# Packed context values for a latent attention, a quantiser of one operation less, and another order for the last three batches' tail

## The chip, the cores and the metric

One Trainium2 chip, eight cores, each with the same program on its own eighth of the batches: no data passes between cores. The metric is the device time of one launch in microseconds, that of the slowest core. The engines are PE (TensorE: matmuls and transposes), ACT (ScalarE), DVE (VectorE), POOL (GpSimd) and SP, whose queue issues the DMAs. Results of matmuls land in eight PSUM banks, numbered 0 to 7, each 128 rows of 512 fp32 numbers.

## The reference

64 batches of 128 tokens with 128 channels go through four layers, each an attention over a context of 77 rows and a feed-forward part. The change lies in layer 3 and in the end of layer 2:

```python
# L2 feed-forward: a mixture, 2 shared and 16 routed experts, 4 chosen for each token
up_s = einsum('th,seh->tse', xt, shared_up);  up_r = einsum('th,reh->tre', xt, routed_up)
act = gelu(up_r, approximate=False) * gate[:, :, None]
# L3 attention: the context beside the tokens is key and value
x = layernorm(ctx, gm, bm);  lat = layernorm(tokens, gl, bl)
q = lat @ Wq;  kv_input = concatenate([x, lat], axis=1)      # 77 + 128 = 205 rows
k = kv_input @ Wk;  v = kv_input @ Wv                        # 16 heads of 64
out = softmax(q k^T * SCALE) v;  tokens += out @ Wo
# L3 feed-forward, with a 4-bit quantisation by blocks of 16
def fp4_quant_dequant(x):
    scale = max(|block|) / 6.0;  xn = block / scale
    return _GRID[searchsorted(_MID, |xn|)] * sign(xn) * scale
gate = fp4(x) @ fp4(w_gate).T;  y = fp4(x) @ fp4(w_up).T     # 352 wide
h = silu(gate) * y;  tokens += fp4(h) @ fp4(w_down).T
```

## The kernel before

**Stages.** A core holds 8 batches `b` of 128 tokens in SBUF and runs eight phases: attention, experts, attention, experts, `tanh_attention` (phase 4), `mixture` (phase 5), the latent attention (phase 6, `attention` with layer 3) and `quantised` (phase 7, the feed-forward of layer 3). Each engine has an instruction list of its own, and all of them come from the same loop over `order_of_steps` (L1931): a phase has heads (work before its first step) and steps. Engines meet at semaphores alone, so an engine that waits holds everything behind it in its list.

**The latent attention.** A batch takes four steps, one for each group of four heads: step i is batch i // 4, group i % 4, for i below 32, and three more steps run the pipeline out. PE's part of a step (`tensor_step` L349): the scores of the next group (the mask's row L269, then four products of 64x205, L275), the transposes of the probabilities (`turn_probs` L297, in two parts: 77 context rows to bank 2, 128 token rows to bank 3), and the value product, four pairs of matmuls (context rows L324, token rows L325). DVE takes the maximum of a group's scores (L656), its negative (L665), the reciprocal (L561) and the normalisation (L564). ACT takes the exponential (L485) and copies the turned probabilities (L454, L460) and the products (L472) out of PSUM.

**Projections** of a batch go into free slots of the steps of the batch before. `TURNS` names them, `AT` gives each its slot (group, slot): `out` is the output product (L237) of an earlier batch, `k` and `q` the keys and queries (L219, L223), `xt` the turned tokens (L209), `vx` the values of the 128 token rows (L228) and `vc` those of the 77 context rows (L226). `vc` and `vx` have two halves of 512 columns, so a batch has two products [77x512], each copied out by ACT (L421), and two [128x512] (L423). They use banks 6 and 7 by turns; `take(pe, bank)` makes PE wait until the phase before has released a bank.

**The mixture** runs in heads and steps of its own: a batch is turned (`turn_x` L1363), routed (L1367), multiplied up (`product_up` L1377), gated on DVE (L1486), turned (L1390) and multiplied down (L1400). Its first heads stand between steps of the tanh attention's end, where DVE adds that attention's last outputs (`part_y` L933). Its last step is a `product_down` alone.

**The guest.** Phase 7 has few steps of its own: most of it is a guest in the steps of phase 6. For a batch: statistics of the tokens (L1814, L1816), variance and root on POOL (L1833, L1835), NORMED (L1818), a quantisation in ten operations (`Quantiser.step`, L1585 to L1605, tile `part_xq`), XT (a transpose, L1850), GATE and UP (L1852, L1857: 352 columns each), TANH on ACT (L1873), SILU and H on DVE (L1820, L1822), a second quantisation (`part_hq`), HT (L1860), Y (L1863), ADDED (L1824). Batch b starts at step 4b + 8; the tables `vector_at`, `tensor_at`, `scalar_at` and `pool_at` give each operation of each batch its step and the gap within it:

```python
    VECTOR_AT = {STATS: (0, 5), MOMENTS: (0, 5), NORMED: (1, 0), QX: (1, 0), QX + 1: (1, 1), ...
                 SILU: (5, 0), H: (5, 1), QH: (5, 2), ...
    def vector_gap(dve, i, gap):
        for b in range(NB):
            for op, at in vector_at[b].items():
                if at == (i - start(b), gap):
                    vector_op(dve, b, op)
```

So DVE has STATS and MOMENTS of guest batch b in the last gap of step 4b + 8, and the first gap of step 4b + 9 holds SILU of batch b - 1 and NORMED and QX of batch b; within a gap the lower batch comes first. The operations of a batch form a chain of one semaphore, each waiting for the one before it. UP waits for SILU, since both use bank 5 in most batches; the scores of the next step stand behind UP in PE's list.

**SP** loads inputs, loads the layer's weights `w6` into `w2` once phase 2 is done, and at the end stores the output in four parts of two batches (L2078).

## Time and profile before

| | us |
|---|---|
| median of 3 runs | 774.91 (774.05 to 775.34) |
| the profiled execution's own time | 770.51 |
| its span, slowest core (core 0) | 768.9 |
| spans of the other cores | 767.2 to 768.8 |
| busy on core 0: PE | 702.4 (91% of the span) |
| DVE | 483.0 (63%) |
| ACT | 384.7 (50%) |
| POOL | 132.6 (17%) |

The span runs from the first to the last instruction of a core; the time of the execution holds 1.6 us more around it. In the trace, the mixture's heads start near 473 us, the first scores of the latent attention are at 530.65 us, scores of its step 31 at 723.67 us, and the last output is stored at the end of the span. A line of a timeline is one instruction or several merged (x4: four), with its start and length, its line in the kernel, what it writes and reads, and in brackets how long its engine sat idle before it and who ended that wait. "busy" counts no waiting.

### The profile page before, as it was taken

What the parts mean: (1) busy time and instruction counts of PE and PEld (TensorE: products, weight loads), DVE (VectorE), ACT (ScalarE), POOL (GpSimd) and SP (SyncE); (2) the same over time, 40 slices, a digit from 0 to 9 for tenths busy, and PEclk for the clock granted to TensorE, in tenths of its full rate; (3) what the DMA queues carried; (4) which work ended last, traced back from release to release, by engine and by line L of the source; (5) the groups of instructions that cost most, each with busy time, mean ns of one, the idle gap of its engine ahead of it and who ended that gap; (6) DMA issues with size and microseconds to landing.
All of it is one profiled execution on the core that took longest, in us unless ns stands there. A gap on an engine that the chain in (4) does not pass through costs nothing.

```text
span 768.9 us, 18451 instructions; the slowest of 8 cores (767.2 to 768.9 us)
## 1 busy us (share of the span) xinstructions
PE 702.4 (91%) x5797; PEld 593.6 (77%) x5797; DVE 483.0 (63%) x1381; ACT 384.7 (50%) x985; POOL 132.6 (17%) x218
## 2 busy tenths in 40 slices
PE   5999999889999899999999998898999999999854
PEld 4777899778888799998888877776777777777632
DVE  3898567698888776764333434763445756755663
ACT  2676333265665522223333334445877667766520
POOL 3211232200000122111000004741002211201110
PEclk9999999999999999999999999999999999999895
DMA  6950000000000030000000000000000000000000
GB/s 185 304 188 3 1 1 2 2 1 2 1 1 2 2 111 2 2 1 2 2 1 1 2 1 2 1 1 2 2 1 3 1 1 9 1 1 8 1 8 7
DMA packets 4373, 16.72 MB, mean 22 GB/s; under 512 B 684, under 2 KB 3309, under 8 KB 3514
## 3 DMA queue, kind: packets, MB, share of 16 engines
q1 hardware_dynamic: 4138, 15.48, 6.5%
q8 instruction: 51, 0.84, 0.4%
q14 instruction: 40, 0.33, 0.2%
q10 hardware_dynamic: 144, 0.08, 0.0%
HBM read 15.03 MB, written 0.52 MB: 20 GB/s over the span
## 4 chain that ended last, share of the span: by engine, by line
PE 67%; DVE 12%; issue 12%; ACT 4%; POOL 3%; DVEq 1%; DMA 0%; POOLq 0%; ACTq 0%
PE banks L1130 8%; PE banks L297 5%; PE banks L1142 4%; PE banks L805 4%; PE banks L237 4%; PE banks L848 4%; PE banks L219 3%; PE banks L226 3%; PE banks L223 2%; PE banks L275 2%; POOL r_ex L1019 2%; PE banks L825 2%; PE banks L320 2%; PE banks L798 2%; PE banks L324 2%
## 5 line engine op out<-in xcount | busy, mean ns | idle before, releaser
L1130 PE MATMUL banks<-part_xn_t,w 128*128 128x128 f32 x768 | 101.4, 276 | 0.0
L1130 PEld LDWEIGHTS banks<-part_xn_t,w 128*128 128x128 f32 x768 | 93.4, 192 | 0.2 <-issue 0.2
L64 POOL TENSOR_SCALAR rstd<-moments 128x1 f32<-128x1 f32 x64 | 13.0, 204 | 456.7 <-DVE moments L58 456.4
L1142 PE MATMUL banks<-w,part_h 128*128 128x128 f32 x512 | 74.7, 279 | 0.0
L297 PE MATMUL banks<-constants,part_probs 128*77 128x128 f32 (+1 forms) x512 | 72.5, 277 | 0.2 <-issue 0.2
L297 PEld LDWEIGHTS banks<-constants,part_probs 128*77 128x77 f32 (+1 forms) x512 | 60.0, 147 | 9.4 <-issue 7.6
L1142 PEld LDWEIGHTS banks<-w,part_h 128*128 128x128 f32 x512 | 64.8, 192 | 0.9 <-issue 0.2
L1019 POOL TENSOR_TENSOR r_ex<-constants,r_shifted 128x8 f32<-128x8 f32 (+1 forms) x24 | 49.9, 2079 | 67.6 <-DVE r_shifted L1015 67.6
L656 DVE TENSOR_REDUCE part_peak<-banks 128x4 f32<-128x820 f32 (+1 forms) x48 | 44.8, 933 | 26.1 <-PE banks L275 22.4
L1274 DVE SCALAR_TENSOR_TENSOR x_all<-banks,part_gates,x_all 128x128 f32<-128x128 f32 x128 | 44.3, 346 | 21.2 <-PE banks L1142 16.2
L485 ACT ACTIVATE part_probs<-banks,part_minus_peak 128x205 f32<-128x205 f32 x128 | 53.3, 433 | 2.6 <-DVE part_minus_peak L665 2.6
L1213 ACT ACTIVATE part_silu<-banks 128x256 f32<-128x256 f32 x64 | 24.5, 383 | 52.0 <-PE banks L1130 49.1
L454 ACT ACTIVATE part_probs_t<-banks 77x512 f32<-77x512 f32 x64 | 37.9, 592 | 19.8 <-PE banks L297 19.6
L564 DVE TENSOR_TENSOR part_probs<-part_probs,part_recip 128x820 f32<-128x820 f32 (+1 forms) x48 | 45.1, 939 | 3.4
L460 ACT ACTIVATE part_probs_t<-banks 77x512 f32<-77x512 f32 (+1 forms) x64 | 37.9, 592 | 6.1 <-PE banks L297 6.0
L66 POOL TENSOR_TENSOR rstd<-rstd,constants 128x1 f32<-128x1 f32 x64 | 36.3, 568 | 10.1 <-POOL rstd L64 0.9
L848 PEld LDWEIGHTS banks<-v,part_probs_t 78*128 78x128 f32 x256 | 32.2, 192 | 7.4 <-issue 7.4
L561 DVE RECIPROCAL part_recip<-part_total 128x8 f32<-128x8 f32 (+1 forms) x64 | 12.0, 187 | 32.4 <-ACT part_probs L485 30.2
L848 PE MATMUL banks<-v,part_probs_t 78*128 78x65 f32 x256 | 32.2, 269 | 0.0
L1244 DVE TENSOR_TENSOR part_h<-banks,part_silu 128x256 f32<-128x256 f32 x64 | 26.9, 421 | 7.6 <-ACT part_silu L1213 6.9
L275 PE MATMUL banks<-part_k_t,part_q_t 64*128 64x205 f32 x256 | 31.7, 366 | 0.0
L472 ACT ACTIVATE w<-banks 128x256 f32<-128x256 f32 x32 | 12.3, 383 | 38.1 <-PE banks L325 38.1
(243 smaller groups left out, 1565.6 us busy)
## 6 DMA issues: line engine op xcount, KB each, us to landing
w<-in_w SPq DMA_DIRECT2D x1, 3076.0 KB, 26.4
w<-in_w SPq DMA_DIRECT2D x1, 2064.0 KB, 13.7
w<-in_w SPq DMA_DIRECT2D x1, 2060.0 KB, 16.3
w<-in_w SPq DMA_DIRECT2D x1, 2049.5 KB, 30.1
w<-in_w SPq DMA_DIRECT2D x1, 2049.0 KB, 9.3
w<-in_w SPq DMA_DIRECT2D x1, 1160.0 KB, 32.3
x_all<-in_x SPq DMA_DIRECT2D x4, 128.0 KB, 9.5
out_x<-x_all SPq DMA_DIRECT2D x4, 128.0 KB, 1.8
```

Of the source, the lines that this page charges most:

```text
L275: last = nc.tensor.matmul(score[:, r, c * NK:(c + 1) * NK], q_t[par][rows, ch * S:(ch + 1) * S], k_t[par][rows, ch * NK:(ch + 1) * NK], st ...
L297: last = nc.tensor.transpose(pt[part][0:height, j * 128:(j + 1) * 128], p[:, r, keys], k.ident)
L454: nc.scalar.activation(probs_t[0:C, 0, :], pt[0][0:C, :], ACT.Copy).then_inc(t0_free, 1)
L460: nc.scalar.activation(probs_t[0:height, 1, :], pt[1][0:height, :], ACT.Copy).then_inc(t1_free, 1)
L485: last = nc.scalar.activation(p[:, r, c * NK:(c + 1) * NK], score[:, r, c * NK:(c + 1) * NK], ACT.Exp, bias=minus_peak[:, h:h + 1], scale= ...
L564: nc.vector.tensor_tensor(p, p, recip[0][:, :].rearrange("p (r s) -> p r s", r=2).unsqueeze(3).to_broadcast([S, 2, SL, NK]), ALU.mult).the ...
L656: nc.vector.tensor_reduce(peak[:, :].rearrange("p (r s) -> p r s", r=2), heads_of(raw, NK), AX, ALU.max).then_inc(peak_done, 1)
L848: last = nc.tensor.matmul(pv[:, r, c * VD:(c + 1) * VD], probs_t[gg][:, r, c * S:(c + 1) * S], v[vp][:, gg * HG + 2 * c + r, :], start=Tru ...
L1019: self.nc.gpsimd.tensor_tensor(self.ex, self.k.euler[:, 0:1].to_broadcast([128, self.e]), self.shifted, ALU.pow).then_inc(self.r.ex_ready, 1)
L1130: last = nc.tensor.matmul(up(n)[:, j * 128:(j + 1) * 128], w_in[:, col:col + 128], xn_t[b % 2][:, :], start=True, stop=True)
L1142: last = nc.tensor.matmul(down[m % 2][:, i * 128:(i + 1) * 128], h[m % 4][:, (2 * i + c) * 128:(2 * i + c + 1) * 128], w_out[:, (u * PER + ...
L1274: nc.vector.scalar_tensor_tensor(out=row, in0=down[m % 2][:, i * 128:(i + 1) * 128], scalar=gates[bb % 2][:, e:e + 1], in1=row, op0=ALU.mu ...
```

## The change

**Packed values.** The 16 products `vc` [77x512] and their 16 copies on ACT leave the latent attention. The context rows of all 8 batches (8 x 77 = 616) are packed side by side by one POOL copy into `mask_hi`, which is free by then (`k.packed`), and multiplied in five tiles of 128 rows (the last has 104), two halves each: ten products q0 to q9, each with one copy by ACT into `row_tiles` (part of `w3`). q0 and q1 stand in the mixture's heads 6 and 7, q2 to q6 in its steps 1, 7, 13, 19 and 25, q7 in its last step, all in bank 6; q8 stands in the latent attention's step 0 in bank 2 (`pt[0]`) and q9 in step 1 in bank 3 (`pt[1]`), before `turn_probs` needs these banks. SP then moves the rows to where each batch's values are read: 13 DMAs from SBUF to SBUF, `rows_in(0)` to `rows_in(5)` ahead of the output stores, `rows_in(6)` behind the first two batches' store and `rows_in(7)` behind the next. For b of 2 and above SP waits until the value products of batch b - 2 are done. The first value product of a batch waits for its rows.

**The quantiser** does in nine operations what took ten: the multiplication by 1 - 2^-24 goes into the product with the source.

**The tail.** Silu of batches 5, 6 and 7 is one activation, Silu instead of Tanh and SILU on DVE; `exp_first` at step 32 loads its table. The tables of batches 4 to 7 are new, `BANKS` gives batches 5 to 7 banks of their own, a gap's guest operations are issued from the highest batch down, and the output product of batch 6 moves from step 32 to the end of step 30.

```diff
@@ attention
-        TURNS = [("out", 0), ("vc", 0), ("vx", 0), ("vc", 1), ("vx", 1), ("xt", 0),
-                 ("k", 0), ("q", 0), ("k", 1), ("k", 2), ("q", 1), ("k", 3)]
-        AT = [(0, 0), (0, 1), (0, 2), (0, 3), (1, 0), (1, 1), (1, 3), (2, 1), (2, 2), (2, 3), (3, 1), (3, 2)]
+        TURNS = [("out", 0), ("vx", 0), ("vx", 1), ("xt", 0), ("k", 0), ("q", 0), ("k", 1), ("k", 2), ("q", 1), ("k", 3)]
+        AT = [(0, 0), (0, 2), (1, 0), (1, 1), (1, 3), (2, 1), (2, 2), (2, 3), (3, 1), (3, 2)]
+    LAST_BUT_ONE = (2, 3)
@@ in_slot
-            if AT[i] == (g, s):
+            if AT[i] == (g, s) and not (layer == 3 and b == NB):
+        if layer == 3 and (b, g, s) == (NB - 1, *LAST_BUT_ONE):
+            run(NB - 2, 0, before(NB, 0))
@@ turn_probs, value_product (g == 2), tensor_step
+        if n == 2 and layer == 3:
+            pe.wait_ge(k.row_out, 9 + part)
+            pe.wait_ge(k.rows_in[b % 2], landed(b, C))
+        if layer == 3 and i == 0:
+            take(pe, 2)
+            k.values_in(pe, 8, pt[0])
+        if layer == 3 and i == 1:
+            take(pe, 3)
+            k.values_in(pe, 9, pt[1])
@@ scalar_step of the attention
+        if layer == 3 and i == G * NB:
+            nc.scalar.activation(exp_first[:, :], k.ident[:, 0:1], ACT.Silu)
@@ tanh_attention, POOL, step 4
+            nc.gpsimd.tensor_copy(k.packed.rearrange("p (b c) -> p b c", c=C), k.kv6[:, :, 0:C]).then_inc(k.rows_packed, 1)
@@ mixture
+    def values_in(pe, q, row_bank=row_bank):
+        t, half = divmod(q, 2)
+        rows = min(128, k.packed.shape[1] - 128 * t)
+        if q == 0:
+            take(pe, 6)
+            pe.wait_ge(k.loaded[6], k.loads[6])
+            pe.wait_ge(k.rows_packed, 1)
+        elif q < 8:
+            pe.wait_ge(k.row_out, q)
+        nc.tensor.matmul(row_bank[0:rows, :], k.packed[:, 128 * t:128 * t + rows], k.w2[:, 2048 + 512 * half:2560 + 512 * half],
+                         start=True, stop=True).then_inc(k.row_full, 1)
+    ROWS_AT = {1: 2, 7: 3, 13: 4, 19: 5, 25: 6}
...
+        if j in (6, 7):
+            values_in(pe, j - 6)
...
         if b == NB:
+            values_in(pe, 7)
             return product_down(pe, NB - 1)
@@ Quantiser.step
-            ins = v.tensor_scalar(inverse, inverse, 1.0 - 2.0 ** -24, None, ALU.mult)
+            ins = v.scalar_tensor_tensor(out=blocks(ratio), in0=wide(inverse), scalar=1.0 - 2.0 ** -24, in1=blocks(src), op0=ALU.mult, op1=ALU.mult)
@@ quantised
+    BANKS = [(5, 5)] * (NB - 3) + [(7, 7), (5, 1), (2, 3)]
-    vector_at[NB - 2] |= {STATS: (0, 2), MOMENTS: (0, 3), NORMED: (0, 4), QX: (0, 4), ...
+    vector_at[NB - 2] = {STATS: (0, 2), MOMENTS: (0, 3), NORMED: (1, 0), QX: (1, 2), QX + 1: (1, 4), QX + 2: (1, 4), QX + 3: (1, 4),
-    vector_at[NB - 1] |= {STATS: (-2, 0), MOMENTS: (-2, 0), NORMED: (-2, 2), QX: (-2, 2), ... SILU: (0, 0), H: (0, 1), ...
+    vector_at[NB - 1] = {STATS: (-2, 1), MOMENTS: (-2, 1), NORMED: (-2, 2), QX: (-2, 2), ... H: (0, 2), ...
+                link(nc.scalar.activation(silu[t][:, :], bank(b)[:, 0:F], ACT.Silu), b)
@@ vector_gap
-        for b in range(NB):
+        for b in reversed(range(NB)):
@@ SP
+            def rows_in(b):
+                pieces = packed_rows(b, C)
+                sp.wait_ge(k.row_out, 2 * pieces[-1][0] + 2)
+                if b < 2:
+                    sp.wait_ge(*layers[4].x_ready(NB - 1))
+                else:
+                    sp.wait_ge(*k.rows_read(b - 2))
+                for t, row, key, n in pieces:
+                    sp.dma_start(k.row_values[b % 2][key:key + n, :], k.row_tiles[row:row + n, t, :]).then_inc(k.rows_in[b % 2], 16)
+            for b in range(6):
+                rows_in(b)
```

The order of the instructions moves at three places. PE in the mixture's head, where the tanh attention's last output product (L789) stands ahead of the mixture's first full `product_up`, before:

```order
L789 MATMUL banks<-w,part_o_t 128x128 x8
L1377 MATMUL banks<-w,part_xn_t 128x512 x2
L1377 MATMUL banks<-w,part_xn_t 128x128
L1363 MATMUL banks<-constants,xn 128x128
L1367 MATMUL banks<-w,part_xn_t 128x16
L1390 MATMUL banks<-constants,part_h 128x128 x9
L1363 MATMUL banks<-constants,xn 128x128
```

and with the change (L808 is the output product, L1438 a packed product, L1402 `product_up`, L1388 `turn_x`, L1392 `route`, L1415 `turn_h`):

```order
L808 MATMUL banks<-w,part_o_t 128x128 x8
L1438 MATMUL banks<-w,mask_hi 128x512 x2
L1402 MATMUL banks<-w,part_xn_t 128x512 x2
L1402 MATMUL banks<-w,part_xn_t 128x128
L1388 MATMUL banks<-constants,xn 128x128
L1392 MATMUL banks<-w,part_xn_t 128x16
L1415 MATMUL banks<-constants,part_h 128x128 x4
L1438 MATMUL banks<-w,mask_hi 128x512
L1415 MATMUL banks<-constants,part_h 128x128 x5
L1388 MATMUL banks<-constants,xn 128x128
```

Two packed products now stand between the output product and `product_up`, and a third between two transposes of `turn_h`, all of them ahead of the next `turn_x`.

DVE behind the scores of group 20 (the first of batch 5; L56 and L58 are the statistics of the tokens for phase 6, L561 the reciprocal of the next normalisation), where two guest batches meet, before:

```order
L56 BN_STATS stats<-x_all 128x6
L58 BN_AGGR moments<-stats 128x2
L1814 BN_STATS part_stats<-x_all 128x6
L1816 BN_AGGR part_moments<-part_stats 128x2
L1820 SCALAR_TENSOR_TENSOR part_silu<-part_silu,banks 128x352
L1818 TENSOR_SCALAR part_xn<-x_all,part_moments,part_rstd 128x128
L1585 TENSOR_REDUCE part_qx_peak<-part_xn 128x8
L561 RECIPROCAL part_recip<-part_total 128x4
```

and with the change (L1883 and L1885 are STATS and MOMENTS, L1887 NORMED, L1642 QX, L1889 SILU, L578 the reciprocal):

```order
L56 BN_STATS stats<-x_all 128x6
L58 BN_AGGR moments<-stats 128x2
L1883 BN_STATS part_stats<-x_all 128x6
L1885 BN_AGGR part_moments<-part_stats 128x2
L1887 TENSOR_SCALAR part_xn<-x_all,part_moments,part_rstd 128x128
L1642 TENSOR_REDUCE part_qx_peak<-part_xn 128x8
L1889 SCALAR_TENSOR_TENSOR part_silu<-part_silu,banks 128x352
L578 RECIPROCAL part_recip<-part_total 128x4
```

NORMED, which waits for POOL's root, and QX now stand ahead of SILU, which stood ahead of both. The same is so behind the scores of groups 12, 16 and 24.

PE in the attention's steps 30 and 31, before (L1863 is Y of batch 5, L237 the output product of batch 6, L1850 XT of batch 6):

```order
L325 MATMUL banks<-part_probs_t,w 64x128
L1863 MATMUL banks<-w,part_hq_t 128x128 x3
L297 MATMUL banks<-constants,part_probs 77x128 x4
L237 MATMUL banks<-w 128x128 x8
L1850 MATMUL banks<-constants,part_xq 128x128
L297 MATMUL banks<-constants,part_probs 128x128 x4
L1852 MATMUL banks<-w,part_xq_t 128x352
```

and with the change, a step earlier (L239 is the output product, L1930 HT of batch 5, L271 the mask's row of the last scores):

```order
L330 MATMUL banks<-part_probs_t,w 64x128
L239 MATMUL banks<-w 128x128 x8
L301 MATMUL banks<-constants,part_probs 77x128 x4
L301 MATMUL banks<-constants,part_probs 128x128 x4
L1930 MATMUL banks<-constants,part_hq 128x128 x2
L1930 MATMUL banks<-constants,part_hq 96x128
L271 MATMUL banks<-mrow,ones 128x2x77 x2
```

The output product of batch 6 now stands ahead of the last group's scores; before it came behind them and behind that step's value product.

## Rows read from the trace of the kernel before

**Rows 1.** The page's chain that ended last, by engine, whole span.

```profile
PE 67%; DVE 12%; issue 12%; ACT 4%; POOL 3%; DVEq 1%; DMA 0%; POOLq 0%; ACTq 0%
```

**Rows 2.** Cores: span and mean granted clock of two of the eight.

```profile
core 0: 768.9 us, clock 0.981
...
core 3: 767.2 us, clock 0.983
```

**Rows 3.** Timeline of core 0, PE, steps 3 and 4: start, length, instruction, [idle <-releaser].

```profile
549.32 1.02 PE L226 MATMUL banks<-w,kv 128*77 128x512 f32 x2
550.18 1.02 PE L228 MATMUL banks<-w,kv 128*128 128x512 f32 x2
...
556.80 0.30 PE L269 MATMUL banks<-mrow,ones 128*128 128x154 bf16 x2 [0.63 <-ACT part_probs L485]
```

**Rows 4.** Timeline of core 0, ACT, step 4.

```profile
554.42 0.59 ACT L421 ACTIVATE part_v<-banks 77x512 f32<-77x512 f32 x1 [0.63 <-PE banks L226]
554.92 0.42 ACT L485 ACTIVATE part_probs<-banks,part_minus_peak 128x205 f32<-128x205 f32 x1
```

**Rows 5.** Timeline of core 0, PE, the mixture's head and its last step.

```profile
473.22 2.02 PE L789 MATMUL banks<-w,part_o_t 128*128 128x128 f32 x16
...
519.81 0.91 PE L1400 MATMUL banks<-w,part_h_t 128*128 128x128 f32 x6 [1.55 <-DVE x_all L1490]
```

**Rows 6.** Timeline of core 0, DVE, the tanh attention's last output.

```profile
476.70 0.28 DVE L933 TENSOR_TENSOR part_y<-banks,bias_rows 128x128 f32<-128x128 f32 x1
```

**Rows 7.** Timeline of core 0, PE, the latent attention's head and step 1.

```profile
528.90 1.06 PE L226 MATMUL banks<-w,kv 128*77 128x512 f32 x2 [0.75 <-ACT part_k_t L403]
...
535.33 0.30 PE L269 MATMUL banks<-mrow,ones 128*128 128x154 bf16 x2 [1.17 <-ACT part_probs L485]
```

**Rows 8.** Timeline of core 0, DVE, step 20.

```profile
656.84 0.52 DVE L1820 SCALAR_TENSOR_TENSOR part_silu<-part_silu,banks 128x352 f32<-128x352 f32 x1 [0.86 <-ACT part_silu L1873]
657.55 0.35 DVE L1818 TENSOR_SCALAR part_xn<-x_all,part_moments,part_rstd 128x128 f32<-128x128 f32 x1 [0.20 <-POOL part_rstd L1835]
658.01 0.28 DVE L1585 TENSOR_REDUCE part_qx_peak<-part_xn 128x8 f32<-128x128 f32 x1
```

**Rows 9.** Timeline of core 0, PE: the scores of groups 20, 21 and 28.

```profile
652.29 0.30 PE L269 MATMUL banks<-mrow,ones 128*128 128x154 bf16 x2
...
658.53 0.30 PE L269 MATMUL banks<-mrow,ones 128*128 128x154 bf16 x2
...
705.81 0.30 PE L269 MATMUL banks<-mrow,ones 128*128 128x154 bf16 x2
```

**Rows 10.** Windows of core 0: length, busy time of each engine, granted clock.

```profile
475.20:488.80 13.60, 10.03 (x56) 7.05 (x56) 9.99 (x41) 5.58 (x13) 10.22 (x7) 1.00 0.01 2
478.70:482.20 3.50, 1.88 (x12) 1.45 (x13) 2.06 (x10) 2.46 (x6) 1.38 (x3) 1.00 0.00 0
715.50:718.90 3.40, 1.52 (x15) 0.94 (x14) 2.81 (x10) 2.71 (x10) 0.00 (x0) 1.00 0.00 0
718.90:725.70 6.80, 6.38 (x37) 4.92 (x35) 4.29 (x9) 3.64 (x13) 2.41 (x4) 0.50 0.00 1
```

**Rows 11.** The last of these windows on core 3.

```profile
718.90:725.70 6.80, 6.17 (x55) 4.74 (x52) 4.87 (x9) 3.89 (x15) 2.32 (x4) 0.82 0.00 1
```

**Rows 12.** Timeline of core 0, PE and DVE, the tail.

```profile
750.42 0.45 PE L1850 MATMUL banks<-constants,part_xq 128*128 128x128 f32 x1 [5.85 <-DVE part_xq L1605]
...
743.97 0.34 DVE L1818 TENSOR_SCALAR part_xn<-x_all,part_moments,part_rstd 128x128 f32<-128x128 f32 x1 [1.52 <-POOL part_rstd L1835]
...
757.89 0.18 DVE L1592 TENSOR_SCALAR part_qh_inverse<-part_qh_inverse 128x22 f32<-128x22 f32 x1
```

**Rows 13.** Timeline of core 0, ACT: the table load of the mixture's end.

```profile
518.65 1.28 ACT L435 ACT_TABLE_LOAD   x1
519.94 0.20 ACT L435 ACTIVATE part_exp_first<-constants 128x1 f32<-128x1 f32 x1
```

**Rows 14.** The page's DMA issues: the output stores.

```profile
out_x<-x_all SPq DMA_DIRECT2D x4, 128.0 KB, 1.8
```

More of the change, by code:

```diff
@@ L456, in scalar_step @@
             in_slot(b, g, 0, evacuate_act)
+        if layer == 3 and i == 0:
+            k.values_out(act, 8, pt[0])
         if i >= 2:
@@ L474, in scalar_step @@
         in_slot(b, g, 3, evacuate_act)
+        if layer == 3 and i == 1:
+            k.values_out(act, 9, pt[1])
         if guest:
@@ L1401, in product_down, with values_out @@
         last.then_inc(y_full, 1)
+    def values_in(pe, q, row_bank=row_bank):
[9 more added lines that the diff above has]
+                         start=True, stop=True).then_inc(k.row_full, 1)
+    def values_out(act, q, row_bank=row_bank):
+        t, half = divmod(q, 2)
+        rows = min(128, k.packed.shape[1] - 128 * t)
+        act.wait_ge(k.row_full, q + 1)
+        nc.scalar.activation(k.row_tiles[0:rows, t, 512 * half:512 * half + 512], row_bank[0:rows, :], ACT.Copy).then_inc(k.row_out, 1)
+    ROWS_AT = {1: 2, 7: 3, 13: 4, 19: 5, 25: 6}
+    k.values_in, k.values_out = values_in, values_out
     def tensor_head(pe, j):
@@ L1780, in after, with links_before @@
             engine.wait_ge(chain[own(b)], base(b) + links)
+    def links_before(b, op):
+        if b >= NB - 2:
+            return {UP: TANH, TANH: SILU}.get(op, op - (op > UP))
+        return op - (b == NB - 3 and op >= UP)
     def before_op(engine, b, op):
-        late = {UP: TANH, TANH: SILU, SILU: UP} if b >= NB - 2 else {}
-        after(engine, b, late.get(op, op))
+        after(engine, b, links_before(b, op))
     def link(ins, b):
@@ L1790, in bank @@
     def bank(b):
-        return k.psum[:, 5 if b < NB - 2 else 2 * (b - NB + 2), :]
+        return k.psum[:, BANKS[b][0], :]
     def bank_up(b):
-        return bank(b) if b < NB - 2 else k.psum[:, 2 * (b - NB + 2) + 1, :]
+        return k.psum[:, BANKS[b][1], :]
     def quantise(engine, b, op, first, quant, out, src, on_pool):
         i = op - first
+        first = links_before(b, first)
         if i == 0:
@@ L1872, in scalar_op @@
         elif op == TANH:
-            link(nc.scalar.activation(silu[t][:, :], bank(b)[:, 0:F], ACT.Tanh, scale=0.5), b)
+            if b < NB - 3:
+                link(nc.scalar.activation(silu[t][:, :], bank(b)[:, 0:F], ACT.Tanh, scale=0.5), b)
+            else:
+                link(nc.scalar.activation(silu[t][:, :], bank(b)[:, 0:F], ACT.Silu), b)
         else:
@@ L1903, in vector_step @@
     def vector_step(dve, j):
-        for gap in range(6):
+        for gap in range(9):
             vector_gap(dve, HOST_STEPS + j, gap)
@@ L1944, in order_of_steps, with packed_rows, landed @@
     return order
+def packed_rows(b, c):
+    at, end, pieces = b * c, (b + 1) * c, []
+    while at < end:
+        n = min(end, (at // 128 + 1) * 128) - at
+        pieces.append((at // 128, at % 128, at - b * c, n))
+        at += n
+    return pieces
+def landed(b, c):
+    return 16 * sum(len(packed_rows(i, c)) for i in range(b % 2, b + 1, 2))
 class Shapes:
@@ L2003, in build @@
         k.ones_in, k.null_in, k.stored = sem("ones_in"), sem("null_in"), sem("stored")
+        k.row_full, k.row_out, k.rows_packed, k.rows_in = sem("row_full"), sem("row_out"), sem("rows_packed"), [sem(f"rows_in{i}") for i in range(2)]
+        k.packed, k.row_tiles = k.mask_hi[:, :, :].rearrange("p b c -> p (b c)"), k.w3[:, 1024:6144].rearrange("p (t n) -> p t n", n=1024)
         layers = k.layers = [Layer() for _ in range(PHASES)]
```

101 lines of the change are left out of this document (61 added, 40 removed).

## The prediction

> **What bounds the kernel now.** I read the views in this order. First the chain that ended last: two thirds of it are PE and 12% DVE [rows 1], so a product taken off PE counts where PE has no idle ahead of the next scores, and elsewhere the wait in front of PE counts. Then the cores: core 0, the slowest, ends 1.7 us behind core 3, and its mean clock is lower [rows 2]. Then PE's timeline in the stretches that the change touches: the mixture's heads, the latent attention, the last 63 us. Last the other engines at each wait found there. The sum is made against the profiled execution, 770.51 us; the median of the three runs is 774.91, 4.4 more, and I shift the sum's result by that.
>
> **Mixture.** It gains eight products of 128x512. One takes .86 us on PE, the pitch of such products one behind the other [rows 3]: 549.32 to 550.18 for two. In the heads, q0 has to wait for DVE's last addition of the tanh attention, since bank 6 comes free only there. PE is done with the output product at 475.24 [rows 5], DVE starts the addition at 476.70 and needs .28 [rows 6], so PE sits idle some 1.8 us. q0 to q3 are 3.5 us of products. Against these 5.3 us stand the pauses of the same stretch: of 13.6 us PE works 10.03 [rows 10], so 3.57 are idle. q0 to q3 and the new wait push the work behind them into them, but short round trips to ACT and DVE stay; I take 3.1 as absorbed: **+2.2**. Bounds: +1.7 if all is absorbed, +5.3 if nothing is. q4, q5, q6 stand in steps in which PE has no idle to speak of: 3 x .87 = **+2.6**. q7 goes ahead of the last `product_down`, which waits 1.55 us for DVE anyway [rows 5]: 0, and .87 if that wait weren't there. The POOL copy of 616 columns stands in the tanh attention, where nothing near waits for POOL: 0, at most what delays one root by a copy. Mixture: **+4.8**.
>
> **Latent attention to the scores of group 28.** Sixteen `vc` products and sixteen copies on ACT go. Six terms:
> - Head and batch 0: -.9. The `vc` product of the head waited .75 for the keys' copy [rows 7]; taking it away shortens the exponential's way, and the next scores waited 1.17 for that exponential [rows 7]. q8 and q9 come back at .87 and partly fill the same idle.
> - Batch 1: -1.65, two products less what ACT's chain keeps.
> - Batch 2: -2.07: .87, and 1.2 since in its second step the exponential stood behind the copy of the second `vc` [rows 4], and the scores waited .63 for it [rows 3].
> - Batches 3, 4, 5: -.39 each, -1.17 in all. The first product gives -.87, as does the shorter wait at the end (-.6). But between a batch's first and second scores comes **+1.08**. Before, DVE did SILU at 656.84 to 657.36 and then NORMED at 657.55, which waits for POOL's root [rows 8]. Now NORMED and the maximum QX come first: QX ends at 658.29, and SILU, .1 behind it, takes .52 and ends at 658.9. UP waits for SILU, and the next scores stand behind UP, so they start near 659.65 instead of 658.53; the interval from 652.29 [rows 9] grows from 6.24 to some 7.35, though PE has a product less in it. PE idles some 1.9 us ahead of UP.
> - Batch 6: -1.31. POOL has no root for phase 6 ahead of the guest's there, so NORMED is hardly late.
> - Batch 7: -.87.
>
> Sum: **-8.0**. Ends: -13.9 if each of the 16 products gave its .87, and -5 if in batches 1 and 2 the copies on ACT turn out to be off the path.
>
> **Tail.** From the scores of group 28 at 705.81 [rows 9] to the end are 63.1 us. The step with the 1.88 idle at 715.50 to 718.90 [rows 10] loses most of it, as DVE no longer does the guest's work ahead of the peak. The output product of batch 6 goes ahead of the last scores, so the last one of batch 7 comes some 3.0 sooner. Behind it the chain is statistics, root (NORMED waits 1.52 for POOL [rows 12]), nine operations of `part_xq`, XT at 750.42 after 5.85 idle [rows 12]. In that chain DVE interleaves batch 6's quantisation; the new tables push most of that out of the way: -2.3. XT of batch 7: -5.35. Silu by one activation takes out one DVE operation of .52 and .1 of spacing: -.62. The fused multiplication takes out the .18 of L1592 [rows 12] and .1: -.28. Sum: **-6.25**. Ends: -.9 if XT doesn't come sooner, -8 if also the other quantiser operations shrink the spacing.
>
> Silu's table load stands at ACT's step 32. A load takes 1.28 us, and the activation that needs it starts at once [rows 13], and ACT is not the late one there: 0. The Trainium skill, "ScalarE: Activation LUTs", section "What ACT_TABLE_LOAD costs", counts a drain of 1.38 us on top of the load. By it Silu of batch 5 would come about .6 later and the sum would be +.6. The load in this trace has no such drain behind it, so I go by the row.
>
> **DMAs.** SP gets 13 moves within SBUF. The nearest row is an output store of 128 KB, 1.8 us to landing [rows 14]. A batch's rows are issued some 12 us or more ahead of their use, also those of batch 7 behind the second store: 0. A move would have to take over six times as long to be seen.
>
> **Sum without the clock:** +4.8 - 8.0 - 6.25 = -9.4, which gives 761.1, and **765.5** for the median.
>
> **The clock.** Before, in 715.50 to 718.90 PE worked 1.52 of 3.40 us, and right behind it the granted clock was .50 (1.2 of 2.4 GHz) for 6.8 us on core 0 [rows 10], but .82 on average on core 3 [rows 11], so about half of the low time, and core 3 ended 1.7 us sooner [rows 2]: 3.4 us of low clock cost about 1.7. In the mixture's head 1.88 of 3.50 us of work didn't drop it [rows 10]. The new idles of 1.9 us ahead of UP, three of them, look like the one that dropped it. I expect two falls of one such stretch: +3.4, **768.9**. Bounds: none (0) and each of four pauses twice as long (+13.4).
>
> **Rivals.**
> - **B, no fall.** The pauses ahead of UP lie among dense products, unlike the one at 715.5, which followed a thin stretch. Then 765.5.
> - **C, no pause ahead of UP.** If POOL's root is sooner than in rows 8, SILU isn't late and these three steps give .87 instead of costing 1.08: 3 x 1.95 = 5.9 less, and no fall: 759.6. Against it: the root depends on statistics behind the same peak as before.
> - **D, slower: the clock.** It falls behind all four new pauses (three ahead of UP, one ahead of q0), each time for 6.8 us as on core 0: 4 x 3.35 = 13.4, against -9.4: 778.9. From the third full fall on it outweighs the gains. For it: the fall at 718.9 came behind a pause of the same length; against it: the mixture's head had pauses before too, and no fall. The Trainium skill, "TensorE: Matmul & The Clock Gate", section "A second HAM failure mode: psum-queue depth-cycling", tells of a kernel that paused briefly between groups of matmuls often enough for its clock to go up and down. The pauses here come from banks and copies too, and by that rule the change would be a loss, this rival.
> - **E, the tail doesn't shrink.** XT of batch 7 stays where DVE's chain puts it, since a rearranged list fills DVE just as much. Then 3.1 of the sum is left, and with the two falls 775.2. For it: DVE sits in a long row of dependent operations there, and the new order puts batch 5's behind it too.
> - **F, rows late.** The moves wait in SP's list behind stores that wait for late guest batches, and two batches stand 5 us each: 778.9. Against it: the 12 us of lead.
>
> **Numbers.** The forecast has .43, B .18, C .07, D .13, E .15, F .04. A measurement of this kernel tells .2%, 1.55 us, from no change. Faster: forecast, B, C and a piece of E, .70; same: the rest of E, .13; slower: D and F, .17. The range runs from 761 (B, less what is uncertain in the tail) to 777 (E, with a further fall); C and D lie outside, .17 and F.
>
> **What would show it.** Right if, in the profile after, q0 starts at 477 behind DVE's addition and q7 adds nothing; the intervals between first and second scores of batches 3 to 5 are near 7.3 with an idle of 1.9 ahead of UP; the first scores of the latent attention come 4.8 us later and those of group 28 3.2 sooner; the last XT comes some 8.5 sooner; the clock shows low stretches of 3.4 us. Wrong if SILU isn't late, if the clock is low for more than 14 us ahead of the tail, or if the last XT lies no nearer to the scores of group 28.

## The result, and the profile after

The changed kernel takes 772.69 us (median of 8 runs), the kernel before 774.75: ratio 0.9971, 95% interval 0.996 to 0.9982. In 3 of the 8 runs of the changed kernel the clock of one die stayed low over a long stretch; such runs are in the medians here and below, but the ratios leave them out. The change is 2.1 us faster where 6.0 were forecast. The profiled execution took 772.85 us; its cores are spread as those before [rows 2] were not. Some of them:

```profile
core 0: 764.4 us, clock 0.983
core 1: 764.7 us, clock 0.983
core 2: 771.0 us, clock 0.972
...
core 6: 764.5 us, clock 0.984
core 7: 770.1 us, clock 0.974
```

The best cores end 4.5 us sooner than core 0 did before, the slowest 2.1 later, and the ones that end late have the lower mean clock. The order of instructions is the same on all. So the profile splits into two questions: what the new order gives on a core whose clock stays up, and what the clock takes. Below, a fall is a stretch in which the granted clock is .50, the lower of its two levels.

**The mixture's head**, timeline of core 6, PE (answers to [rows 5, 6]):

```profile
473.02 2.02 PE L808 MATMUL banks<-w,part_o_t 128*128 128x128 f32 x16
477.14 1.10 PE L1438 MATMUL banks<-w,mask_hi 128*128 128x512 f32 x2 [2.11 <-DVE part_y L952]
479.08 1.10 PE L1438 MATMUL banks<-w,mask_hi 128*128 128x512 f32 x2 [0.84 <-ACT w L1446]
480.01 2.10 PE L1402 MATMUL banks<-w,part_xn_t 128*128 128x512 f32 x6
...
532.64 1.02 PE L1438 MATMUL banks<-w,mask_hi 128*104 128x512 f32 x2
```

q0 starts at 477.1 behind DVE's addition, as worked out, and q1 waits another .84 for q0's copy. The first scores of the latent attention are at 534.49 on this core, 4.0 after the 530.5 of before. The prediction's sign for this place was 4.8; the wait of .75 ahead of the head's `vc` [rows 7] is gone, q8 (at 532.64) takes that product's place, and the prediction had booked this gain under the latent attention. Counted from the start of the output product (L808, before L789) the first scores come 57.4 us later on every core before, and 61.4 with the change on the three cores without a fall in between.

**The three steps in which SILU comes late**, timeline of core 0, ACT, DVE and PE (answers to [rows 8, 9]):

```profile
657.04 0.47 ACT L1944 ACTIVATE part_silu<-banks 128x352 f32<-128x352 f32 x1 [0.41 <-PE banks L1922]
...
659.14 0.35 DVE L1887 TENSOR_SCALAR part_xn<-x_all,part_moments,part_rstd 128x128 f32<-128x128 f32 x1 [1.58 <-POOL part_rstd L1905]
659.60 0.29 DVE L1642 TENSOR_REDUCE part_qx_peak<-part_xn 128x8 f32<-128x128 f32 x1
659.80 0.51 DVE L1889 SCALAR_TENSOR_TENSOR part_silu<-part_silu,banks 128x352 f32<-128x352 f32 x1
...
653.88 0.30 PE L271 MATMUL banks<-mrow,ones 128*128 128x154 bf16 x2
...
660.46 0.83 PE L1927 MATMUL banks<-w,part_xq_t 128*128 128x352 f32 x2 [1.67 <-DVE part_silu L1889]
661.13 0.30 PE L271 MATMUL banks<-mrow,ones 128*128 128x154 bf16 x2
```

DVE sits idle 1.58 us for POOL's root while SILU's input, that ACT wrote by 657.5 (L1944, TANH), lies ready, UP waits 1.67, and the interval between the scores is 7.25 (661.13 - 653.88) where 6.24 stood. 7.35 and a pause of 1.9 were forecast. Of the two batches before it, the first (scores of groups 12 and 13) has 7.25 too, the second (16 and 17) 7.60.

**The tail**, timeline of core 6, PE and ACT (answers to [rows 12]):

```profile
735.30 0.30 PE L1920 MATMUL banks<-constants,part_xq 128*128 128x128 f32 x1 [1.89 <-POOL part_xq L1660]
735.54 3.35 PE L239 MATMUL banks<-w 128*128 128x128 f32 x16
...
746.48 0.45 PE L1920 MATMUL banks<-constants,part_xq 128*128 128x128 f32 x1 [3.76 <-DVE part_xq L1660]
...
728.46 1.28 ACT L480 ACT_TABLE_LOAD   x1
729.75 0.20 ACT L480 ACTIVATE part_exp_first<-constants 128x1 f32<-128x1 f32 x1
```

The last XT comes 40.7 us behind the scores of group 28 (705.76 on this core), 44.6 before: -3.9, where -5.35 was forecast. The output product of batch 7 takes 3.35 us instead of the 2.02 of before:

```profile
738.47 2.02 PE L237 MATMUL banks<-w 128*128 128x128 f32 x16
```

The clock fell in it, behind pauses of 1.76 (at 728.52) and 1.89; on the eight cores this product takes 3.17 to 3.65 us.

**Where the clock falls.** Windows of core 2, each 5 us long (answer to [rows 10]):

```profile
15.00:20.00 5.00, 4.50 (x16) 3.39 (x14) 3.07 (x7) 2.05 (x5) 1.65 (x3) 0.50 0.88 281
480.00:485.00 5.00, 4.16 (x6) 1.65 (x6) 0.60 (x1) 1.19 (x2) 1.20 (x2) 0.50 0.00 0
610.00:615.00 5.00, 4.67 (x30) 3.52 (x31) 4.67 (x15) 1.20 (x3) 0.01 (x1) 0.69 0.00 0
640.00:645.00 5.00, 5.00 (x39) 4.32 (x39) 3.98 (x13) 1.22 (x5) 0.59 (x2) 0.74 0.04 15
740.00:745.00 5.00, 3.72 (x17) 3.53 (x17) 2.52 (x6) 0.28 (x1) 0.99 (x2) 0.66 0.00 0
```

Core 2 has falls in the first attention, in the mixture's head, twice behind a pause ahead of UP, and in the tail. Core 0 at 640 to 645 shows 1.00, and at 15 to 20 too: the same instructions in the same order, and no fall. The first of these places lies in a part that the change doesn't touch. In the profile before no core had a fall ahead of 715 us. The stretches give each fall a price: from the output product to the first scores it is 61.4 us without one, 63.1 on cores 0 and 5 and 64.3 on cores 2, 3 and 7; from the scores of group 12 to those of 24 it is 79.7 without one, 81.2 with one, and 82.8 on core 2 with two.

### The profile page after: what moved, and what is told of

Same layout as the page of the kernel before. It is cut to its first block, busy times and chain, and to the rows that moved or that the text cites. A ratio compares the mean times of both kernels' runs of the same rounds, so it can differ in the third digit from the quotient of the medians.

```text
span 771.0 us, 18412 instructions; the slowest of 8 cores (764.4 to 771.0 us)
## 1 busy us (share of the span) xinstructions
PE 703.6 (91%) x5785; PEld 595.9 (77%) x5785; DVE 479.7 (62%) x1361; ACT 382.8 (50%) x981; POOL 133.2 (17%) x219
## 4 chain that ended last, share of the span: by engine, by line
PE 66%; DVE 13%; issue 11%; ACT 5%; POOL 4%; DVEq 1%; DMA 0%; ACTq 0%; POOLq 0%
PE banks L1154 8%; PE banks L301 5%; PE banks L1166 4%; PE banks L239 4%; PE banks L824 4%; PE banks L867 4%; PE banks L221 3%; PE banks L277 3%; ACT part_probs L502 2%; PE banks L225 2%; PE banks L844 2%; PE banks L325 2%; PE banks L257 2%; PE banks L817 2%; PE banks L1402 2%
## 5 line engine op out<-in xcount | busy, mean ns | idle before, releaser
L578 DVE RECIPROCAL part_recip<-part_total 128x8 f32<-128x8 f32 (+1 forms) x64 | 12.0, 187 | 33.5 <-ACT part_probs L502 31.4
L329 PE MATMUL banks<-part_probs_t,part_v 77*64 77x128 f32 x256 | 29.2, 297 | 2.9 <-ACT part_probs_t L473 2.8
```

## The experiments

All times are medians of the runs, against the kernel before on the same chip (774.1 to 774.6 us). "Head" is the mixture's head (475 to 490 us), "middle" 605 to 645, "start" 10 to 25; a count is the number of the 8 cores of the profiled execution with a granted clock under 1.00 there. "25" stands for the transposes of experiments 9 to 11 and 13.

| run | us | ratio to before (interval) | start | head | middle |
|---|---|---|---|---|---|
| before, as a kernel | 774.45 | 0.9995 (0.9984 to 1.0006) | 6 | 4 | 0 |
| the changed kernel | 772.69 | 0.9971 (0.9960 to 0.9982) | 4 | 5 | 4 |
| change, again | 771.13 | 0.9964 (0.9951 to 0.9977) | 5 | 6 | 2 |
| SILU first | 768.48 | 0.9921 (0.9907 to 0.9935) | 4 | 6 | 0 |
| q0 late | 767.48 | 0.9908 (0.9895 to 0.9922) | 3 | 0 | 7 |
| two places filled | 768.13 | 0.9917 (0.9901 to 0.9933) | 3 | 0 | 0 |
| SILU first, q0 late | 764.24 | 0.9869 (0.9852 to 0.9886) | 6 | 0 | 0 |
| values only | 772.42 | 0.9981 (0.9972 to 0.9989) | 6 | 8 | 0 |
| tail only | 772.31 | 0.9971 (0.9959 to 0.9982) | 4 | 4 | 0 |
| before, 25 behind waits | 775.05 | 1.0012 (1.0003 to 1.0021) | 3 | 0 | 0 |
| change, 25 behind waits | 773.27 | 0.9985 (0.9975 to 0.9995) | 4 | 6 | 2 |
| SILU first, q0 late, tail filled, 25 behind waits | 763.09 | 0.9855 (0.984 to 0.9869) | 3 | 0 | 0 |
| SILU first, all ten in the mixture | 766.15 | 0.9897 (0.9879 to 0.9915) | 3 | 0 | 0 |
| before, 25 ahead of waits | 772.39 | 0.9978 (0.9969 to 0.9987) | 0 | 1 | 0 |
| change, longer pauses filled, 25 ahead of waits | 765.64 | 0.9895 (0.9869 to 0.992) | 0 | 0 | 0 |
| SILU first, q0 late, tail filled, 25 ahead of waits | 759.34 | 0.9823 (0.9802 to 0.9845) | 0 | 0 | 0 |

**1. The kernel before again**, no edit.

> The kernel before, run as a kernel of its own, to see the span and clock of each core in several executions. Theory P (the pauses that the change adds let the clock fall on some cores, and the slowest core sets the time): here all eight cores end within 2 us of each other in every execution, with mean clocks of 0.981 to 0.984, and the first 700 us show no fall. Rival N (falls come by chance in any kernel, in the first 25 us too): spans are spread over 5 us or more here as well.

N held: the cores are spread over 5.7 us, and falls stand in the first 25 us. P did not. Three of the eight cores:

```profile
core 0: 767.3 us, clock 0.983
core 1: 772.9 us, clock 0.970
...
core 6: 773.0 us, clock 0.970
```

Falls in the start and in the head belong to the kernel before too. The profile that the prediction read was an execution in which no core had one, and that is why it stood 4.4 us under the median. Falls in the middle are the change's own.

**2. The change again**, no edit.

> The changed kernel again, on the chip of the next three. Median 771.5 to 773; falls of the clock on some cores at 10 to 25, 475 to 490, 605 to 645 us, each in a part of the executions; the best core ends near 762 to 764.5, the slowest near 770.

As expected. Over ten undisturbed executions of the changed kernel the mean of all cores is 766.8 us and that of the slowest 769.8; over 80 of before they are 770.1 and 772.6. So the slowest core gained 2.8 us and the mean core 3.2.

**3. SILU first.**

```diff
     def vector_gap(dve, i, gap):
-        for b in reversed(range(NB)):
+        for b in (range(NB) if i < 24 else reversed(range(NB))):
```

> The changed kernel with the guest's SILU again ahead of NORMED up to step 23, all else as changed. Theory P: the intervals from the first to the second scores of batches 3, 4 and 5 go from 7.25 to about 5.4 us, 5.6 us less in all, no fall is left between 600 and 645 us, and the median drops from 772.7 by 5.6 and some 1.5 for falls, to about 765.5. Rival W (the wait only moves to the next scores' exponential): the intervals go to 6.5 or more and the median falls by less than 3.

Timeline of core 1, PE, the scores of groups 20, 21 and 22:

```profile
651.17 0.30 PE L271 MATMUL banks<-mrow,ones 128*128 128x154 bf16 x2
...
656.59 0.30 PE L271 MATMUL banks<-mrow,ones 128*128 128x154 bf16 x2
662.70 0.30 PE L271 MATMUL banks<-mrow,ones 128*128 128x154 bf16 x2
```

The first interval went to 5.42, but the next grew from 5.57 to 6.11, so a part of the wait moved on, as W had it, though not to W's 6.5. No core falls in the middle. From the scores of group 12 to those of 24 it takes 75.9 us on every core against 79.7: 3.8 less, not the 5.6 of P, and the median dropped by 2.7 to 4.2, to 768.5 and not to P's 765.5.

**4. q0 late.**

```diff
-    ROWS_AT = {1: 2, 7: 3, 13: 4, 19: 5, 25: 6}
+    ROWS_AT = {1: 0, 5: 1, 9: 2, 13: 3, 17: 4, 21: 5, 25: 6}
-        if j in (6, 7):
-            values_in(pe, j - 6)
...
-        if j in (6, 7):
-            values_out(act, j - 6)
```

> The changed kernel with the first two packed products taken out of the mixture's heads and all of q0 to q6 spread over the mixture's steps 1, 5, 9, 13, 17, 21, 25. Theory P: no pause of 2 us ahead of q0, no fall between 475 and 490 us; but seven products now stand in steps in which PE has no idle, 7 x 0.87 = 6.1 us against 4.8 now, so the first scores of the latent attention come 0.5 to 1.5 us later on a core without falls, and the median stays within 1 us of 772.7, with one place less where cores fall. Rival H (the head's idle was not absorbed in the changed kernel): the first scores come 1 us or more sooner.

P was wrong in the sign: from the output product to the first scores it takes 60.7 us on all eight cores, .7 less than on the changed kernel's cores without a fall. H had the sign, and not its 1 us or more. That the products fill pauses in the mixture's steps fits this, but was not measured by itself. And no core falls in the head. Seven fall in the middle instead, all in the second pause ahead of UP. The cores now end within 2.4 us of each other on average instead of 5, and the median is at 767.5 and not within 1 of 772.7 as P said, though the order itself gave only .7.

**5. Two places filled.**

```diff
+            take(pe, 3)
+            for _ in range(18):
+                nc.tensor.transpose(k.psum[:, 3, 384:512], k.ident, k.ident)
             take(pe, 6)
...
+        if op == UP and b < 3:
+            pe.wait_ge(prev.released[4][0][0], 4 * b + 11)
+            for _ in range(15):
+                nc.tensor.transpose(k.psum[:, 4, 384:512], k.ident, k.ident)
         before_op(pe, b, op)
```

> The changed kernel with transposes of the identity into unused columns in its new pauses: 18 ahead of q0 and 15 ahead of UP of guest batches 0, 1 and 2, results unread. On cores without falls the span stays within 0.5 us of 764.4. Theory P: the falls at 475 to 490 and 605 to 645 us are gone on every core, the slowest core ends near 767.5 and the median near 769.3, 3 us under the changed kernel. Rival N (falls have nothing to do with these pauses): the falls stay where they are, on as many cores, and the median stays at 772 to 773.

P held: no core falls at either place. A step of core 1, PE:

```profile
657.73 1.80 PE L1916 MATMUL banks<-constants 128*128 128x128 f32 x15
659.56 0.83 PE L1934 MATMUL banks<-w,part_xq_t 128*128 128x352 f32 x2
660.22 0.30 PE L271 MATMUL banks<-mrow,ones 128*128 128x154 bf16 x2
```

UP starts no sooner: the interval is 7.24 as in the changed kernel, 12 to 24 takes 79.7, and from the output product to the first scores it is 61.4, on all cores. Only the falls at the two places are gone, and with them 3 to 4.5 us of the median. P had the slowest core near 767.5 and the median at 769.3; they are 765.6 on average and 768.1. The expected span of 764.4 for cores without falls was too long, as the core that it was taken from (core 0) had a fall in the head; of the five cores without a fall up to the tail, four end near 762. This is the run that shows the cause: with order and waits unchanged, falls at these two places cost as much as the change had gained, or more.

**6. SILU first, q0 late**: both edits.

> The changed kernel with both edits: SILU first up to step 23, and no packed product in the mixture's heads. Theory P: the two effects add, 3.8 us less between the scores of groups 12 and 24 and 1 us less ahead of the first scores, the best core ends near 757.5, and with no new pause left the slowest stays within 4 us of it, so the median comes near 763.5. Rival S (the clock falls at another place instead, as it did at 725 to 740 us): the spread of the cores stays at 7 us and the median at 766 to 767.

P held: the two effects add. From the first scores to those of groups 12, 24 and 28 the stretches are 64.9, 75.9 and 25.2 us, the best core ends at 758.5, 4.0 ahead of the slowest, and the median is 764.2 for the 763.5 expected.

**7. Values only**: the change's attention and mixture, with the quantiser, the guest's tables and the gap order of before, no Silu and no earlier output product.

> The kernel before with the packed values alone: quantiser, guest tables, gap order and tail as before. Theory P, by what the traces show: first scores 3.8 us later, 9.2 us less from there to the scores of group 28, since SILU isn't held up, tail as before: 5.4 us under before, some 769. The forecast's own terms (+4.8, -8.0 and three times -1.95 where SILU isn't late) would give 9 us, 765.5. Rival T (the packed values bring nothing, all the gain is the tail's): 774.

From the first scores to those of group 28 it is 64.9, 76.7 and 24.9 us, 8.6 less than before where 9.2 were expected, and with the 17.0 on to those of 31 it is 9.5 less. But all eight cores fall in the head, so the first scores are at 536.4 to 540.7. Of 5.5 us by order (9.5 less 4.0) 1.7 are left in the median, which is 772.4 and not 769.

**8. Tail only**: the reverse, with the 16 context-value products left in place.

> The kernel before with the quantiser of nine operations, the new guest tables, the gap order, Silu by one activation and the earlier output product alone; the 16 context-value products stay in the latent attention. Theory P: from the scores of group 28 to the end 4 us less, but SILU behind NORMED costs 1.1 us in each of three steps, and falls behind those pauses come on top: median 773 to 775. Rival T: the tail brings the whole difference, 770 or less.

SILU behind NORMED costs 2.1 us from 12 to 24 (82.2 against 80.2) and not the 3.3 expected. The tail gives 5.8 on the three cores whose clock stays up until 745: from the scores of 28 to those of 31 it is 17.3 us and from there to the end 40.0, against 63.1 in all before. The forecast's -6.25 is near that; on cores that fall at 730 to 740 it is -4.5 to -5.1. Core 0's 63.1 of before holds the fall at 718.9 [rows 10]; on core 3, with the shorter one [rows 11], the stretch was 62.0. The median, 772.3, lies between P's 773 to 775 and T's 770.

**9, 10, 11. Transposes at the start.** Before and change, and the version of experiment 6 that has also 14, 14, 24 and 18 of them in the tail:

```diff
             pe.wait_ge(*((p_ready, n) if FUSED else (s_free, FREED * n)))
+        if layer == 0 and n < 3:
+            for _ in range((12, 6, 7)[n]):
+                nc.tensor.transpose(k.psum[:, 5, 384:512], k.ident, k.ident)
         if layer == 0:
```

> The kernel before with 12, 6 and 7 transposes of the identity into an unused bank ahead of the first three scores of the first attention (25 in all, unread), where PE waits 1.36, 0.77 and 0.87 us. Theory P (falls come behind pauses, and a fall in the first 25 us brings one in the mixture's head after it): no fall at 10 to 25 us and none at 480 to 490 us, every core ends between 766.5 and 769.5, the median drops from 774.1 to about 771. Rival C (chance, whatever PE does there): both falls stay on about half of the cores and the median stays at 774.

> The changed kernel with the same 25 transposes in the first attention. Theory P: no fall at 10 to 25 us; those at 475 to 490 and 605 to 645 us come behind pauses of 1.7 to 2.1 us of its own and stay on most cores; the slowest core loses 2.2 us less, median about 769. Rival C: 771 to 772.7.

> SILU first, no packed product in the mixture's heads (as in the combined kernel at 764.2), the same 25 transposes at the start, and in the tail 14 ahead of the value product of step 32, 14 ahead of XT of batch 6, 24 ahead of XT of batch 7 and 18 ahead of its HT. Theory P: no fall before the tail, and the clock stays at 1.00 on through most of the tail: from the scores of group 31 to the end 39 us or less instead of 42, the cores end within 2 us of each other, median about 759.5. Rival L (transposes lengthen the tail, since they run at the low clock there and stand ahead of the real work): that stretch is 42 us or more and the median is 762 or more.

I had put them behind PE's waits, so they lengthened the path by about 2.6 us (in the run of before, first scores at 532.4 to 533.3 where there is no fall) and left the pauses as they were. Falls in the start stayed on three or four cores, and all three medians lie above what P had, by 3.6 to 4.3 us. In the run of before no core fell in the head, though three had a fall in the start; so this run alone doesn't bear out that the second comes from the first. The tail of the third is P's: 38.3 to 39.1 us from the scores of 31 to the end, against 40.8 to 42.2 in experiment 6.

**12. All ten products in the mixture's steps.**

```diff
-    ROWS_AT = {1: 2, 7: 3, 13: 4, 19: 5, 25: 6}
+    ROWS_AT = {1: 0, 4: 1, 8: 2, 11: 3, 15: 4, 18: 5, 22: 6, 25: 7, 29: 8}
```

> SILU first, and all ten packed products in the mixture's steps (1, 4, 8, 11, 15, 18, 22, 25, 29 and the last), none in its heads and none in the latent attention. It measures the place of q8 and q9. Theory P: the mixture is 1.7 us longer, the first scores come 0.9 us later than in the combined kernel since q8 no longer stands ahead of them, the interval from scores 1 to scores 2 goes from 5.42 back to 4.7, as the turned probabilities no longer wait for q9's copy: 0.2 us in all, median 764 to 764.6. Rival: the interval stays at 5.4, the wait is that of something else, and the median is 765 or more.

Timeline of core 0, PE, and one window of it:

```profile
539.33 0.30 PE L271 MATMUL banks<-mrow,ones 128*128 128x154 bf16 x2 [1.96 <-ACT part_probs L490]
```

```profile
540.00:545.00 5.00, 5.00 (x30) 4.59 (x28) 3.19 (x8) 3.42 (x14) 0.74 (x2) 0.66 0.00 0
```

From the output product to the first scores it takes .8 us more than in experiment 6, and the stretch to the scores of group 12 is .6 shorter on cores without a fall, near what P had; the interval that q9's copy had lengthened is back at 4.73. But q9 had been standing in a pause ahead of the second scores, which was 1.1 us with it. Without it that pause is 1.96 us, and behind it four of eight cores fall, where none did in any other profiled execution. The interval behind it is 6.2 to 6.4 on these cores, and the median 766.15 instead of 764.2. Where q9 stands, it costs little on the path and shortens that pause.

**13. Before, with the transposes ahead of the waits**: the same 25, at the head of `scores`.

> The kernel before with the 25 transposes in the first attention, now ahead of PE's waits, so that they fill the pauses instead of standing behind them. Theory P: as expected of the first attempt, no fall in the first 25 us and none in the mixture's head, first scores of the latent attention at 530 to 531 us on every core, every core between 766.5 and 769.5, median near 771 where before has 774.2. Rival C (falls come by chance whatever PE does there): both stay on half of the cores, median 774.

P held in the main: not one core falls in the start and one in the head, and the path is no longer. The median is 772.4, for the 771 expected, and the kernel before is 2.2 us faster by 25 transposes that compute nothing.

**14. The change with every longer pause filled.**

> The changed kernel with every longer pause filled ahead of its wait: 25 transposes at the start, 18 ahead of q0, 15 ahead of UP of guest batches 0 to 2, 14 and 14 in the steps 32 and 33, 24 and 18 ahead of the last XT and HT. Order and waits are those of the change. Theory P: no fall before 745 us; from the first scores to those of group 12 64.9, to 24 79.7, to 28 25.2, to 31 17.0, to the end 39; every core ends between 759.5 and 762, median about 763, that is 8 to 9 us less than the changed kernel. Rival M (the falls were not the loss, the order is): spans of 763 to 766 and a median of 768 or more, as in the run with the first two places filled.

```profile
core 0: 760.1 us, clock 0.997
...
core 7: 762.5 us, clock 0.996
```

All cores lie in 760.0 to 762.5, near the 759.5 to 762 expected, the stretches are the change's own (64.9, 79.7, 25.2, 16.9) and the last 38.3 to 39.5. The median is 765.6 us, 5.5 and 7 less than the changed kernel in its two measurements, not the 8 to 9 expected. A part of the miss lies outside the cores' spans: in this run the time is 2.8 to 3.8 us above the slowest core's span, in the changed kernel 1.8 to 1.9. What fills it, no run tells. Two cores have a fall at 255 us, in a part without an edit, which no other run shows. The order and the waits are the change's.

**15. All together**: experiment 6, with the transposes of 13 and those of the tail.

> The version with SILU first, no packed product in the mixture's heads, tail transposes and start transposes, the latter ahead of the waits. Theory P: 2.7 us less than the same kernel with them behind the waits (763.1), since they no longer stand on the path: median 759.5 to 760.5, cores within 2 us. Rival L: the start falls come back and take half of it, 762.

P held: 759.34 us, 15 under before, with all cores of the profiled execution within 2 us.

## Why the prediction was right in direction and wrong in size

The forecast gain was 6.0 us and 2.1 came. Two terms of its sum failed. The latent attention was to give 7.1 behind the first scores and gave 5.4. The tail was to give 6.25 and gave 4.2, since the sum had no fall of the clock in the last output product. The other two terms came out in size, the clock by luck.

- **The mixture, +4.8.** Right: q0 behind DVE at 477.1, the first scores 4.0 later, which is +4.8 less the .75 at the attention's start. q7 adds nothing: the last `product_down` behind it waits .70 instead of 1.55.
- **The latent attention, -7.1 from first scores to those of group 28** (-8.0 with the -.9 for its head). Mis-sized: 175.1 us went to 169.7, -5.4. Batch by batch, from the first scores of one to those of the next:

| batch | forecast | measured |
|---|---|---|
| 0 | -.9 with the head | +.1 |
| 1 | -1.65 | -1.75 |
| 2 | -2.07 | -1.8 |
| 3, 4, 5 | -.39 each | -.1, +.1, -.5 |
| 6 | -1.31 | -1.4 |
| 7 | -.87 | 0 |

In batch 0 the second interval grew from 4.71 to 5.42, as PE waits .50 there for the copy of q9, which I had priced at PE's time alone; experiment 12 shows it. In batches 3 to 5 the pauses ahead of UP came as forecast, but in batch 4 the interval was .35 longer than in the others, and the shorter wait at the end, put at .6, came whole in batch 5 only. The .87 of batch 7 was booked in the wrong stretch: its second `vc` product stood at 708.01, behind the scores of group 28.
- **The tail, -6.25.** The order gave what the sum had, and the clock took it. The output product of batch 7 comes 2.9 us sooner behind the scores of group 28 (3.0 forecast). From there to XT it is 9.6 us in tail only on a core without a fall, 2.3 less than the 11.95 of before, as forecast; in the changed kernel it is 10.9, since the product takes 3.35 for 2.02. So -4.2 is left of the term. Another .4 stands behind the last addition: SP issues the last store .8 us after its start in every profiled version with the packed values, .4 before and in tail only. What holds it there was not settled.
- **The sum with the tail's falls, but with none in the head or the middle,** is so -5.6 and not -9.4.
- **The clock, +3.4.** The size came out (5.6 less the 2.1 measured is 3.5) and the picture was not right, so the agreement is luck: it leaves out the 1.3 in the tail. I took falls for an event that each core has or has not at a given place, priced from one execution. The runs show a chance for each core at each pause, and the slowest of eight sets the time: the falls in the middle, and those in the head, on 11 of 16 cores for 4 of 16 of before. The price was wrong too. Core 0 ended 1.7 us behind core 3, but .6 of that was there at the first scores; from the scores of group 28 to the end they differ by 1.1. And .82 over the window of [rows 11] is low for 2.4 of 6.8 us, not half; another 1.0 lay ahead of the window. The prices that the stretches show are 1.7 and 2.9 in the head and 1.5 in the middle.
- **The sign "low for more than 14 us ahead of the tail"** occurred on core 2: by its 5 us windows the clock was low there for some 20 us (estimate), of which the first attention, that the change doesn't touch, has a third.
- **The baseline.** The shift of 4.4 us to the median was carried over as a constant. Experiment 1 shows falls in the start and in the head on the cores that end late, and experiment 13 shows that half of it goes by filling pauses.
- **Rival D** had the mechanism right and the size too high: on core 2 the clock fell behind three of the four new pauses, which cost 2.9 and 3.1 us there, no core fell behind all four in a profiled execution, and the change is not slower. The Trainium skill, "TensorE: Matmul & The Clock Gate", section "A second HAM failure mode: psum-queue depth-cycling", tells of short pauses between groups of matmuls that make the clock go up and down; the trace agrees, with .50 at 480 to 485 on core 2 behind a pause of 2.11. A loss by 4 us, as I had from that rule, did not come.
- **The table load.** It takes 1.28 us at 728.46, and the activation behind it starts at 729.75. The drain of 1.38 that "ScalarE: Activation LUTs" of the Trainium skill adds in "What ACT_TABLE_LOAD costs" is again not seen, and Silu of batch 5 waited for PE's GATE instead.
- **B, C, E, F** did not occur: falls came, SILU was late, the tail shrank, no value product waited for its rows.

## What to carry to other kernels

On a kernel that PE bounds, an edit has two prices: the path, and the pause that it opens. Here a pause of 1.7 us costs its length once and, on the cores that fall behind it, another 1.5 at half clock (12 to 24 takes 81.2 us on those and 79.7 on the others); one of eight slow cores is enough to set the time. So look at the spread of the cores over several executions ahead of any sum. Put independent work into pauses that can't be removed, as q9 was, or else matmuls that nobody reads: ahead of the wait, since behind it they cost 2.6 us here and left the pauses as they were. And ask in a list of two chains on one engine which of them PE waits for: that one goes first.

## What the runs showed of the hardware

- The same instructions with the same pauses bring a fall on one core and none on its neighbour, and on other cores in the next execution: start, head and middle each on a part of the cores, by the table above. Why one core falls and another doesn't, no run here tells.
- A fall in the start makes one in the head likelier in the kernel before: of its eight cores in experiment 1 the four with a whole fall at 15 to 20 us had one at 480 to 490, the other four none; in tail only four and four in the same way; with the start filled ahead of the waits one core of eight had one. But the changed kernel has falls in the head on cores with none in the start (cores 0 and 5), so this is not the only way to one. Why two places 460 us apart hang together, no run here tells.
- Transposes whose result nobody reads keep the granted clock up. Windows of core 0, the changed kernel and the one of experiment 14, with 42 of them in this stretch:

```profile
745.00:764.40 19.40, 8.23 (x23) 5.02 (x23) 8.43 (x22) 1.83 (x6) 0.00 (x0) 0.50 0.04 14
```

```profile
745.00:760.00 15.00, 7.92 (x40) 6.21 (x40) 6.68 (x17) 1.55 (x5) 0.00 (x0) 0.86 0.03 9
```
